# Attention scores by head in 32-row strips, with another order of TensorE's work and another layout of queries and keys

**Trace summary.** How to read it: one execution, slowest core, us unless ns; L and a number is a source line. 1 busy time by engine, 2 the same in 40 slices (tenths; PEclk the granted TensorE clock), 3 DMA queues, 4 the chain that set the end, 5 groups by cost and what they waited for, 6 DMA issues and landing times.

```text
span 693.2 us, 13833 instructions
## 1 busy us (share of the span) xinstructions
PE 542.9 (78%) x3698; PEld 402.0 (58%) x3698; DVE 466.1 (67%) x1215; ACT 327.6 (47%) x818; POOL 290.8 (42%) x309
## 2 busy tenths in 40 slices
PE   3168898989999999999999943059899998999200
PEld 2034565656666666666666521049899898899200
DVE  5057566767787787787765356976666665666498
ACT  1101566656566566666557675035455454455000
POOL 6533323436564455654223444914444443444200
PEclk9555799999999999999999975569999999999755
DMA  5144344445444454544421072623433333333495
GB/s 137 52 128 137 99 125 116 111 119 148 126 132 126 134 140 121 146 112 123 124 79 36 32 169 66 145 62 97 122 106 108 110 109 108 100 101 88 155 274 177
DMA packets 59073, 81.45 MB, mean 117 GB/s; under 512 B 7886, under 2 KB 50773, under 8 KB 58926
## 3 DMA queue, kind: packets, MB, share of 16 engines
q1 hardware_dynamic: 48646, 60.67, 31.1%
q0 software_dynamic: 6912, 16.86, 8.7%
q10 hardware_dynamic: 3456, 3.16, 1.6%
HBM read 46.36 MB, written 36.26 MB: 119 GB/s over the span
## 4 chain that ended last, share of the span: by engine, by line
DMA 38%; SPq 21%; PE 20%; DVE 12%; issue 6%; POOL 2%; ACT 1%; DVEq 0%; POOLq 0%; ACTq 0%
DMA stage<-hl 22%; SPq L321 8%; SPq L333 7%; PE t_ps L862 6%; PE m_ps L884 4%; DVE yo L1224 4%; DMA xt<-xs 4%; DMA ys<-ysb,xt 4%; DMA mstage<-nmt 4%; DMA xs<-rows,slotu 3%; DVE tcol L1164 2%; PE s_ps L850 2%; PE o_ps L697 2%; PE t_ps L685 2%; PE o_ps L872 1%
## 5 line engine op out<-in xcount | busy, mean ns | idle before, releaser
L935 DVE TENSOR_REDUCE nm<-s_ps 128x2 f32<-128x512 f32 x256 | 171.1, 681 | 76.3 <-PE s_ps L674 74.7
L514 ACT ACTIVATE pt<-t_ps 128x512 f32<-128x512 f32 x256 | 139.3, 599 | 67.1 <-PE t_ps L685 66.0
L482 POOL DMA_INDIRECT ys<-ysb,xt x80 | 78.1, 977 | 117.8 <-DVE ysb L1201 110.1
L674 PE MATMUL s_ps<-kbd,qs 96*128 96x512 f32 x256 | 110.9, 509 | 19.6 <-DMA kbd<-stage 15.7
L685 PE MATMUL t_ps<-qs,kbd 104*128 104x256 f32 x512 | 90.6, 297 | 10.5 <-DMA qs<-mstage 5.9
L685 PEld LDWEIGHTS t_ps<-qs,kbd 104*128 104x128 f32 x512 | 78.7, 193 | 27.5 <-ACT pt L514 9.2
L697 PE MATMUL o_ps<-pt,vt 128*32 128x256 f32 x1024 | 82.7, 395 | 0.0
L862 PE MATMUL t_ps<-w_hi,xtt 128*128 x320 | 79.2, 329 | 1.7 <-DVE xtt L1181 1.7
L448 POOL DMA_INDIRECT xs<-rows,slotu x64 | 64.2, 1003 | 25.1 <-issue 17.5
L674 PEld LDWEIGHTS s_ps<-kbd,qs 96*128 96x128 f32 x256 | 47.9, 206 | 46.3 <-DVE nm L935 17.9
L884 PE MATMUL m_ps<-w_hi,hst 88*128 x320 | 71.3, 304 | 0.2 <-DVE hst L1194 0.2
(11 more groups left out here) (130 smaller groups left out, 987.5 us busy)
## 6 DMA issues: line engine op xcount, KB each, us to landing
stage<-hl SPq DMA_DIRECT2D x96, 128.0 KB
xt<-xs SPq DMA_DIRECT2D x80, 129.0 KB, 2.1
yg<-ys SPq DMA_DIRECT2D x16, 512.0 KB, 4.9
qs<-stage SPq DMA_DIRECT2D x16, 384.0 KB
kbd<-stage SPq DMA_DIRECT2D x64, 96.0 KB
w_lo<-w SPq DMA_DIRECT2D x16, 352.0 KB, 8.7
w_lo<-w SPq DMA_DIRECT2D x1, 2816.0 KB
x_all<-x SPq DMA_DIRECT2D x16, 128.0 KB, 2.1
```

The source lines that it names most:

```text
L482: pool.indirect_dma_start(ys, bass.IndirectOffsetOnAxis(ap=xt[:, i % TS, N + 1:N + 2].bitcast(U32), axis=0), ysb[:, i % TS, :], None, boun ...
L514: act.activation(pt[:, pair % 2, 2 * hh:2 * hh + 2, :].rearrange("p j n -> p (j n)"), t_ps[hh][:, :], ACT.Exp, scale=SCALE).then_inc(exp_d ...
L674: mm = pe.matmul(s_ps[hh][:, :], qs[0:QK, b % QSLOTS, g, c * P:(c + 1) * P], kbd[0:QK, b % QSLOTS, g, 2 * hh:2 * hh + 2, :].rearrange("p j ...
L935: dve.tensor_reduce(nm[:, b % 2, at:at + HG * NC + 1:HG * NC], s_ps[hh][:, :].rearrange("p (j n) -> p j n", j=2), AX.X, ALU.max, negate=Tr ...
```

**Starting point.**

- Time, median of three runs: 698.07 us
- Span of the profiled execution (its own page): 693.2 us
- Busy over the span: PE / weight loads / DVE / ACT / POOL: 542.9 / 402.0 / 466.1 / 327.6 / 290.8 us
- 50 to 100 us: PE busy, granted clock: 44.41 us, 0.75
- 200 to 300 us: PE / DVE / ACT busy, granted clock: 97.68 / 80.42 / 63.40 us, 1.00
- Chain that ended last: DMA / SyncE's queue / PE / DVE: 38% / 21% / 20% / 12%
- its largest part, `stage<-hl`: 22%

**Reference program.**

```python
# 16 batches of x (128 rows of D, 256 columns of N) and as many contexts; 16 heads of 8 channels
q = rotary(proj(Wq, bq, layernorm(x)));  k = rotary(proj(Wk, bk, ctx));  v = proj(Wv, bv, ctx)
scores = einsum('bdhn,bdhm->bhnm', q, k) / sqrt(8)          # per batch and head 256 x 256
x = x + proj(Wm, bm, einsum('bhnm,bdhm->bdhn', softmax(scores), v))
# then a mixture of 16 experts on the 2048 rows: gate, top 4 of 16, shared and routed FFN, weighted sum
x = x + ffn(layernorm(x))
```

**Modification.** Each head's 24 rows of queries and keys (26 with the maxima) now stand in a 32-row strip of their own, in one tile `qk` for both, filled by four loads with contiguous 4 KB pieces in place of one for `qs` and four for `kbd`; the block-diagonal zeros and the DMAs that wrote the rows of ones are gone. A score matmul takes one head and one half of its rows or columns (256 columns), so that the row scores are 512 matmuls of 256 columns in place of 256 of 512, and two strips stand beside each other in the order. A tile of scores (512 columns) is one head with both halves. TensorE issues, for each of the 8 slots of a step, the pair of transposed scores (strips 2, 3 or 0, 1), in every second slot the values, and then the pair of row scores of the other two strips. The row scores have three PSUM banks, and the values one. `hl` has two buffers, and the high parts are staged ahead of the low ones. The output is turned by a matmul with a 36-column matrix that drops the unused rows, and one copy in the routing and a few small operations are left out or joined; the rest is put in other slots, with the waits that this needs.

```diff
 
 TERMS = 3
-QK = HJ * TERMS * HD
-QKM = QK + 2 * HJ
+STRIP = P // HJ
+QK = TERMS * HD
+QKM = QK + 2
...
-        kbd = sb("kbd", [P, QSLOTS, HG, HJ, N], F32R)
-        qs = sb("qs", [P, QSLOTS, HG, N], F32R)
-
-        values_at = here()
-        pt = sb("pt", [P, 2, HJ, N])
+        spare = sb("spare", [P, SPARE])
+        qk = sb("qk", [P, QSLOTS, 2, HG, N], F32R)
...
         ab = sb("ab", [P, 2, 2, N])
-        hl = sb("hl", [P, 2, 2, N], F32R)
+        hl = sb("hl", [P, 2, 2, 2, N], F32R)
...
-        s_ps = [ps("s_ps0"), ps("s_ps1")]
+        s_ps = [ps("s_ps0"), ps("s_ps1"), ps("s_ps2")]
         t_ps = [ps("t_ps0"), ps("t_ps1")]
-        o_ps = [ps("o_ps0"), ps("o_ps1")]
+        o_ps = [ps("o_ps0"), s_ps[2]]
         m_ps = [ps("m_ps0"), ps("m_ps1")]
...
             def stage_split(b):
                 s = b % 2
                 if b >= 2:
-                    sp.wait_ge(q_loaded[(b - 2) % QSLOTS], 80 * ((b - 2) // QSLOTS + 1))
+                    sp.wait_ge(q_loaded[(b - 2) % QSLOTS], 64 * ((b - 2) // QSLOTS + 1))
                 sp.wait_ge(high_ready, b + 1)
+                for i, term in ((0, 0), (0, 1), (1, 0), (1, 2)):
+                    sp.dma_start(stage[s, i, :, term], hl[:, s, i, 0, :].bitcast(F32)).then_inc(staged[s], 16)
                 sp.wait_ge(rot_step, 4 * b + 4)
-                for i, split in ((0, (0, 0, 1)), (1, (0, 1, 0))):
-                    for term, part in enumerate(split):
-                        sp.dma_start(stage[s, i, :, term], hl[:, i, part, :].bitcast(F32)).then_inc(staged[s], 16)
+                for i, term in ((0, 2), (1, 1)):
+                    sp.dma_start(stage[s, i, :, term], hl[:, s, i, 1, :].bitcast(F32)).then_inc(staged[s], 16)
 
             def load_split(b):
                 s, q = b % 2, b % QSLOTS
                 sp.wait_ge(staged[s], 96 * (b // 2 + 1))
                 if b >= QSLOTS:
                     sp.wait_ge(t_ready, 16 * (b - QSLOTS + 1))
-                by_row = stage[s].rearrange("i j t (d g) n -> i (j t d) g n", g=HG)
-                sp.dma_start(qs[0:QK, q].rearrange("r g n -> r (g n)").bitcast(F32),
-                             by_row[0].rearrange("r g n -> r (g n)")).then_inc(q_loaded[q], 16)
+                by_row = stage[s].rearrange("i j t (d g) n -> j (t d) i (g n)", g=HG)
                 for j in range(HJ):
-                    rows_j = slice(j * TERMS * HD, (j + 1) * TERMS * HD)
-                    sp.dma_start(kbd[rows_j, q, :, j, :].bitcast(F32), by_row[1, rows_j]).then_inc(q_loaded[q], 16)
+                    sp.dma_start(qk[strip(j, QK), q].rearrange("r i g n -> r i (g n)").bitcast(F32), by_row[j]).then_inc(q_loaded[q], 16)
 
             def load_max(b):
                 s, q = b % 2, b % QSLOTS
                 if b >= 2:
-                    sp.wait_ge(m_loaded[(b - 2) % QSLOTS], 16 * ((b - 2) // QSLOTS + 1))
+                    sp.wait_ge(m_loaded[(b - 2) % QSLOTS], 32 * ((b - 2) // QSLOTS + 1))
                 sp.wait_ge(nmh_ready, b + 1)
                 sp.wait_ge(nml_ready, b + 1)
                 for i in range(2):
                     sp.dma_start(mstage[s, :, i], nmt[:, i, :].bitcast(F32)).then_inc(mstaged[s], 16)
                 sp.wait_ge(mstaged[s], 32 * (b // 2 + 1))
-                sp.dma_start(qs[QK:QKM, q].rearrange("r g n -> r (g n)").bitcast(F32),
-                             mstage[s].rearrange("j t a n -> (j t) (a n)")).then_inc(m_loaded[q], 16)
+                for i in range(2):
+                    sp.dma_start(qk[QK + i::STRIP, q, 0].rearrange("r g n -> r (g n)").bitcast(F32),
+                                 mstage[s, :, i].rearrange("j a n -> j (a n)")).then_inc(m_loaded[q], 16)
 
             load(0)
             for dst, src in SMALL:
@@ -350,14 +347,7 @@
             load(1)
             load(2)
 
-            sp.wait_ge(fill_done, 3)
...
-                    r = QK + 2 * j
-                    sp.dma_start(kbd[r:r + 2, q:q + 2, :, j, :].rearrange("p q g n -> p (q g) n").bitcast(F32), ones)\
-                        .then_inc(keyones, 16)
+            sp.wait_ge(fill_done, 2)
             for t in STEPS:
                 if live(t + 1):
                     load_split(t + 1)
@@ -371,7 +361,7 @@
                     sp.dma_start(w13_lo[:, :, t, :].bitcast(F32), w13[:, :, t, :]).then_inc(w13_loaded, 16)
 
...
             def high(b):
                 act.wait_ge(rot_step, 4 * b + 3)
-                if b >= 1:
-                    act.wait_ge(staged[(b - 1) % 2], 96 * ((b - 1) // 2 + 1))
-                act.activation(hl[:, :, 0, :], rot[:], ACT.Copy).then_inc(high_ready, 1)
+                if b >= 2:
+                    act.wait_ge(staged[b % 2], 96 * (b // 2))
+                act.activation(hl[:, b % 2, :, 0, :], rot[:], ACT.Copy).then_inc(high_ready, 1)
 
...
                 for hh in range(2):
                     v = 16 * b + 2 * p + hh
                     act.wait_ge(t_ready, v + 1)
-                    pair = PAIRS * b + p
-                    if pair >= 2:
-                        act.wait_ge(pv_done, pair - 1)
-                    act.activation(pt[:, pair % 2, 2 * hh:2 * hh + 2, :].rearrange("p j n -> p (j n)"), t_ps[hh][:, :],
+                    g, j = p // 2, 2 * (1 - p % 2) + hh
+                    if HG * b + g >= 2:
+                        act.wait_ge(pv_done, HG * b + g - 1)
+                    act.activation(pt[:, g % 2, j].rearrange("p c n -> p (c n)"), t_ps[hh][:, :],
                                    ACT.Exp, scale=SCALE).then_inc(exp_done, 1)
 
-            def take_xo(b, half):
-                act.wait_ge(pv_done, PAIRS * b + 4 * (half + 1))
+            def take_xo(b, g):
+                act.wait_ge(pv_done, HG * b + g + 1)
                 if b >= 1:
-                    act.wait_ge(xot_ready, 2 * (b - 1) + half + 1)
-                act.activation(xo[:, 2 * half:2 * half + 2, :].rearrange("p g n -> p (g n)"), o_ps[half][:, :],
-                               ACT.Copy).then_inc(xo_taken, 1)
+                    act.wait_ge(xot_ready, b)
...
-            def scores(b, p):
-                g, c = p // NC, p % NC
+            def scores(b, p, c):
+                g, q = p // 2, b % QSLOTS
                 for hh in range(2):
-                    u = 16 * b + 2 * p + hh
-                    if u >= 2:
-                        pe.wait_ge(max_taken, u - 1)
-                    mm = pe.matmul(s_ps[hh][:, :], qs[0:QK, b % QSLOTS, g, c * P:(c + 1) * P],
-                                   kbd[0:QK, b % QSLOTS, g, 2 * hh:2 * hh + 2, :].rearrange("p j n -> p (j n)"), start=True, stop=True)
-                    mm.then_inc(s_ready, 1)
-
-            def scores_t(b, p):
-                g, c = p // NC, p % NC
+                    j = 2 * (p % 2) + hh
+                    mm = pe.matmul(s_ps[(16 * b + 2 * p + hh) % NS][:, c * N:(c + 1) * N], qk[strip(j, QK), q, 0, g, c * P:(c + 1) * P],
+                                   qk[strip(j, QK), q, 1, g, :], start=True, stop=True)
+                    if c == NC - 1:
+                        mm.then_inc(s_ready, 1)
+
+            def scores_t(b, p, c):
+                g, q = p // 2, b % QSLOTS
                 for hh in range(2):
-                    v = 16 * b + 2 * p + hh
-                    if v >= 2:
-                        pe.wait_ge(exp_done, v - 1)
-                    for j in (2 * hh, 2 * hh + 1):
-                        mm = pe.matmul(t_ps[hh][:, (j % 2) * N:(j % 2 + 1) * N], kbd[0:QKM, b % QSLOTS, g, j, c * P:(c + 1) * P],
-                                       qs[0:QKM, b % QSLOTS, g, :], start=True, stop=True)
-                    mm.then_inc(t_ready, 1)
-
-            def values(b, p):
-                g, c = p // NC, p % NC
-                pe.wait_ge(exp_done, 16 * b + 2 * p + 2)
-                if p % 4 == 0 and b >= 1:
-                    pe.wait_ge(xo_taken, 2 * (b - 1) + p // 4 + 1)
-                if p == 0:
+                    j = 2 * (1 - p % 2) + hh
+                    mm = pe.matmul(t_ps[hh][:, c * N:(c + 1) * N], qk[strip(j, QKM), q, 1, g, c * P:(c + 1) * P],
+                                   qk[strip(j, QKM), q, 0, g, :], start=True, stop=True)
+                    if c == NC - 1:
+                        mm.then_inc(t_ready, 1)
+
+            def rows_of(t, p):
+                if live(t):
+                    if p == 0:
+                        pe.wait_ge(q_loaded[t % QSLOTS], 64 * (t // QSLOTS + 1))
+                    taken = 16 * t + 2 * p + 2 - NS
+                    if taken >= 1:
+                        pe.wait_ge(max_taken, taken)
+                    for c in range(NC):
+                        scores(t, p, c)
+
+            def columns_of(t, p):
+                if live(t - 2):
+                    if p == 0:
+                        pe.wait_ge(m_loaded[(t - 2) % QSLOTS], 32 * ((t - 2) // QSLOTS + 1))
+                    if 16 * (t - 2) + 2 * p >= 2:
+                        pe.wait_ge(exp_done, 16 * (t - 2) + 2 * p)
+                    for c in range(NC):
```

(198 more changed lines are left out.)

139 lines of the change are left out of this document (59 added, 80 removed).

**Predicted.** The prediction took SyncE's round trip through DRAM as the attention's bound: 20.1 us a step instead of 21.0 saves 15 us over some 17 steps, the last steps 8; 698 - 15 - 8 = 675, 673 with small operations removed; range 648 to 691 us.

**Effect.** The edit cost 7.6% of the run time.

The changed kernel takes 752.14 us, median of four runs (742.55 to 753.41), against 697.24 us for the kernel before: a ratio of 1.076 (95% interval 1.069 to 1.084). The range given ended at 691 us, so the time lies outside it and on the other side.

A forecast was written before the change was run, and what follows sets the result against it.

The forecast's parts named there:

- the likeliest case: Whole kernel: 698 - 15 - 8 = 675 us, and 673 us with the small operations removed.
- a step of 20.1 us: Attention: a step, set by SyncE's round trip through DRAM, takes 20.1 us instead of 21.0.
- the strongest way to the other side: Attention: TensorE, idle a quarter of each step, gets a lower clock; step about 22 us, some 712 us; slower by over 1%: 0.05.
- 14 to 15 us a step: Attention: TensorE's need per step after the change, if two strips side by side overlap.
- the 6 of the forecast: TensorE in the attention: a batch's scores fall from some 11.8 us to some 5.6 to 6.5 us.
- The round trip: SyncE's loads, maxima, staging and landing through DRAM in the attention: repeats every 21.0 us, stays, put at 20.1 us.
- The load issues: SyncE in the attention: four loads with simple 4 KB pieces for five lose perhaps 1.2 us a step.
- The start: Start of the attention: counted among some 17 steps at 20.1 us instead of 21.0, saving 15 us together.
- the last steps: End of the attention: no staging behind them, pace of the exponentials and maxima, some 8 us more saved.
- the sort, the experts and the last pass: After the attention: their times stay as they are.

**Why the prediction was wrong.**

**The main cause.** The score matmuls now fill 24 or 26 of the array's 128 rows instead of 96 or 104, and TensorE is granted its full clock for only part of each step. The clock fell from 1.00 to 0.80 between 200 and 300 us, and a step grew from 21.1 to 23.9 us. Two runs show it from both sides. The changed kernel with the same order, but 128 rows in every score matmul, took 703.66 us instead of 752.14, at a clock of 1.00 from 110 to 390 us. The old kernel, untouched but for score matmuls of 24 rows, took 794.81 us instead of 698.70 beside it, at a clock of 0.77 from 110 to 420 us, although TensorE was busy for 309.37 of these 310 us.

**The step that failed.** The sum of the likeliest case took every duration of TensorE at full clock, and with that a step of 20.1 us. A lower clock was named as the strongest way to the other side, but with a chance of 5% and for the wrong reason: it was tied to TensorE being idle for a quarter of each step. TensorE was idle for only 6.2 of 100 us, and the clock fell. Filling its longest empty stretch in each step with full-height matmuls, so that it was busy for 98.95 of 100 us, left the clock at 0.77 there and the time at 751.02 us. And with the same matmuls in another place, whole steps ran at full clock with TensorE idle for 2.2 of 22.0 us. The price was too low as well: about 22 us a step and 712 us were given for this case, and it was 23.9 us and 752 us.

The Trainium skill, "TensorE: Matmul & The Clock Gate", section "What's actually happening", says that the chip sets the clock by how busy TensorE has recently been. The traces agree only if "busy" isn't read as the profile's busy share: 309.37 of 310 us went with 0.77.

**TensorE's work at full clock.** It was said to fall to 14 to 15 us a step. Where added full-height matmuls kept the clock at 1.00 for a whole step, TensorE was busy for 19.86 us of it, 1.5 of them with the added work; that leaves 18.4 us, an estimate, against 20.7 and 20.9 us in two steps of the kernel before. So the change took some 2.4 us off TensorE's step and not the 6 of the forecast. Three sizes were off. By starts, four strip matmuls of 256 columns take 0.43 us and four old ones 0.57 us, not half:

```profile
253.83 0.50 PE L680 MATMUL t_ps<-qk 26*128 26x256 f32 x4
254.26 1.07 PE L712 MATMUL o_ps<-pt,vt 128*32 128x256 f32 x16
255.26 0.50 PE L671 MATMUL s_ps<-qk 24*128 24x256 f32 x4
255.69 1.98 PE L733 MATMUL m_ps<-cst_sb,xo 128*128 128x36 f32 x16
257.60 0.38 PE L680 MATMUL t_ps<-qk 26*128 26x256 f32 x2
257.61 0.39 PE L671 MATMUL s_ps<-qk 24*128 24x256 f32 x2
257.82 0.28 PE L680 MATMUL t_ps<-qk 26*128 26x256 f32 x2
257.83 0.28 PE L671 MATMUL s_ps<-qk 24*128 24x256 f32 x2
```

```profile
270.29 0.64 PE L685 MATMUL t_ps<-qs,kbd 104*128 104x256 f32 x4
270.86 0.64 PE L697 MATMUL o_ps<-pt,vt 128*32 128x256 f32 x8
```

The first of these views is TensorE's timeline after, at full clock, the second that of before. Only in the four slots without values do the transposed and the row pair stand next to each other. In one of them all eight are over in about 0.5 us (257.60 to 258.11), four strips at a time; in another they still ran one pair after the other, in 0.84 us (251.55 to 252.39), which was not explained. The Trainium skill, "TensorE: Matmul & The Clock Gate", section "Part 3: Packing small matmuls — row/col tiling", says that matmuls in different row strips run concurrently; the stretch of 0.5 us agrees. And the turn of the output was not in the sum: with 36 columns it takes 1.9 us at full clock (255.69 to 257.60). It is eight matmuls in the program, as before, but the profile records two for each, and each of the sixteen still loads 128 columns of weights; the old eight are recorded as eight and took two times less than 0.4 us (269.39 to 269.75 is one).

**The round trip.** SyncE's way through DRAM was forecast to stay the longer loop and to set a step of 20.1 us. The load issues were forecast to lose 1.2 us and lost 2.0; the staging issues lost another 1.5, which was not forecast. The wait for the maxima in DRAM grew from 1.3 to 3.4 us on average (18.7 us over 14, 44.6 over 13). A step of 20.1 us did not come true, since TensorE's slowed work became the longer loop: the chain of waits from 200 to 300 us runs through its matmuls, where before the staging's transfers alone had 48.1% of it.

**Start and end.** The start was to save as much a step as the middle, and the last steps 8 us. The 56.9 us that the attention grew are 14.2 until the first batch's `maskb` matmul (one in the routing of each batch), 28.0 over the nine steps that follow, and 14.7 from there to the load of `w2`: this last part took 90.7 us instead of 76.0, at a clock of 0.72 instead of 0.98. In the start the clock was low too, 0.52 instead of 0.75 from 50 to 100 us. That the sort, the experts and the last pass stay as they are was right: 294.6 and 294.7 us.

**What stays open.** With full-height scores the new order takes 0.8% more than the kernel before and 1.0 us more a step; which of its parts costs this was not taken apart. What strips would be worth in this order at full clock is only an estimate, but two runs give the same: steps at a clock of 1.00 took 22.0 us with 1.5 us of added full-height work, and 23.9 us with 3.4 us of it (matmuls in four slots). Less the added work both are 20.5 us, if it delays the step by its whole length, and the kernel before took 21.1. Nor was it taken apart whether the values of the scores bear on the clock, beside the height.

**What to carry to other kernels.**

A matmul that fills few of the array's rows can cost twice: look at the granted clock, not at the busy share, before and after any change that cuts the contraction to strips, and price the case where the clock halves for a part of each step. Strips pay most where several stand next to each other without anything between: here eight matmuls over four strips took 0.5 us, where two fours apart took 2 x 0.43. A pair of strips at a time won 0.14 us in four matmuls, and the clock was lost. A cheap test is to keep the order and change only the height, in both directions.

**What the runs showed that was not expected.**

- Less of the array in use made the same instructions slower: 24 rows instead of 96 and 104 in an otherwise unchanged kernel cost 96 us (794.81 against 698.70 us), with TensorE busy for 309.37 of 310 us.
- Added work that is thrown away made the changed kernel faster: three full-height matmuls a step, behind the 36-column ones, brought it from 752.14 to 729.59 us, from 7.6% to 4.8% behind the kernel before. The same three one slot later brought nothing that the noise lets see (751.02 us, 7.1% behind).
- The clock moves within a step and at the same place of each: from 172 to 340 us its mean is 0.78 in every 24 us.
